# Attention as one pipeline of 24 tiles with 64x64 products, in a four-layer kernel on eight cores

### What does this kernel compute?

```python
# L0 and L3: 16 heads of 64, one shared key and value head, one null key and value
xn = layernorm(x, g_in)
q = (xn @ Wq).reshape(b, n, H, DH).transpose(0, 2, 1, 3) * scale
k, v = xn @ Wkv, split in two; null_kv[0], null_kv[1] put in front
sim = einsum('bhid,bjd->bhij', q, k) + bias      # null column: null_attn_bias
sim = where(causal or mask, neg, sim)
out = einsum('bhij,bjd->bhid', softmax(sim), v)
x = x + layernorm(out.reshape(b, n, H * DH) @ Wo, g_out)
# L1: the same, q and k are l2-normalised and scaled first; the bias is the result of
# a small network over the relative positions
# L2: x = x + moe(x): 8 experts of 128, the best 2 of each token, leaky gate times up, plus a
# shared expert of 256 (run as two more chunks)
```

### What was edited?

- The 24 attention tiles run as one pipeline. Projections are made for pairs of tiles (256 tokens, twelve matmuls of 256 columns where six of 512 stood) and placed in every step; the norm of `x` is made tile by tile, five tiles ahead.
- Scores: `kBD` is gone. Each head and sequence has its own product of 64 rows by 64 columns by 64, on one quarter of the array, 32 a tile instead of 16. The mask is written into PSUM ahead of them by four bf16 products of 64x64 with 512 columns.
- Values: `vBD` is gone, four products of 64x64 with 512 columns a tile instead of two of 128x128 with 512.
- The transposition of `kvt` is now a plain f32 product with a slice of the identity, on keys and values that stand there twice.
- Each inverse root is one `pow` on GpSimd. `y` is normalised by ScalarE as it leaves PSUM, multiplied by `gout` and added to `x` by GpSimd; VectorE keeps only the statistics.
- The exponentials are written to a buffer of their own (`ex`). The null column holds the null bias, and the bias is no longer lessened by it.
- In the experts the leaky gate is one ScalarE function, so that a VectorE maximum over 512 columns goes from each of the 20 chunks. The expert weights are loaded and split earlier, in the steps of L1.
- Each of the last tiles is stored by itself.

```diff
@@ TensorE
...
+            def scores(s):
+                m, t = divmod(s, 2)
+                if s == 0:
+                    pe.wait_ge(mask_ready, 1)
+                if s == NT:
+                    pe.wait_ge(mask_ready, 2)
+                if s == MOE_TILES:
+                    pe.wait_ge(hid_ready, NG * NCH)
+                if s:
+                    pe.wait_ge(scores_used, 2 * s)
+                for b in range(SEQ):
+                    for r in range(2):
+                        row, k = slice(r * S, (r + 1) * S), slot_head(b, r)
+                        mask = maskb[row, mask_of[layer(s)], s % NT, :].unsqueeze(1).to_broadcast([S, NP, S])
+                        nc.tensor.matmul(sc_ps[b * S:(b + 1) * S, k], sequence[row, b, :], mask,
+                                         start=True, stop=False, skip_group_check=True)
+                if t == 0:
+                    for bank, count in queries_freed(m):
+                        pe.wait_ge(item_free[bank], count)
+                    if cosine(s):
+                        wait_freed("kT", m)
+                    else:
+                        pe.wait_ge(keys_ready, m + 1 if s < NT else m - NT // 2 + 1)
+                for n in range(NP):
                     for b in range(SEQ):
+                        at = t * P + b * S
+                        for r in range(2):
+                            row, k = slice(r * S, (r + 1) * S), slot_head(b, r)
+                            keys = kU[row, m % 2, at:at + S] if r or cosine(s) else kvT[row, m % 2, t * SEQ + b, 0, :]
+                            last = nc.tensor.matmul(sc_ps[b * S:(b + 1) * S, k, n, :], qT[row, m % 2, n, at:at + S],
+                                                    keys, start=False, stop=(n == NP - 1),
+                                                    skip_group_check=True)
                 last.then_inc(scores_done, 1)
...
+            def values(s):
+                m, t = divmod(s, 2)
+                if t == 0:
+                    wait_freed("kvt", m)
+                pe.wait_ge(prT_ready, 2 * s + 2)
+                if s:
+                    pe.wait_ge(oT_ready, 2 * s)
+                if s == MOE_TILES:
+                    pe.wait_ge(moe_done, 2 * NG)
+                for b in range(SEQ):
+                    for r in range(2):
+                        row, c = slice(r * S, (r + 1) * S), slot_head(b, r)
+                        last = nc.tensor.matmul(pv_ps[c * DH:(c + 1) * DH, b, :], vD[row, m % 3, t * SEQ + b, :],
+                                                prT[row, :, b * S:(b + 1) * S], start=True, stop=True, skip_group_check=True)
+                    last.then_inc(pv_done, 1)
...
+            def step(s):
+                if due(s - 2, s):
+                    values(s - 2)
+                scores(s)
+                if due(s - 1, s):
+                    probs_transposed(s - 1)
+                if due(s - 2, s):
+                    out_projection(s - 2)
+                items(s)
...
@@ ScalarE
...
+            def take_y(s):
+                sa.wait_ge(y_normed, s + 1)
+                if s >= 2:
+                    sa.wait_ge(x_done, s - 1)
+                at = s % 2
+                nc.scalar.activation(yt[:, at, :], y_bank(s), ACT.Identity, bias=y_shift[:, at:at + 1], scale=y_rstd[:, at:at + 1]
+                                     ).then_inc(y_taken, 1)
...
-                nc.scalar.activation(act[c % 2], gate_ps[c % 2], ACT.Copy, scale=SLOPE).then_inc(act_ready, 1)
+                nc.scalar.activation(act[c % 2], gate_ps[c % 2], ACT.Prelu, alpha=SLOPE).then_inc(act_ready, 1)
...
@@ GpSimd
...
+            def y_norm(s):
+                at = s % 2
+                pool.wait_ge(y_stats_done, s + 1)
+                if s >= 2:
+                    pool.wait_ge(y_taken, s - 1)
+                linked(ts(y_var[:, at:at + 1], y_mv[:, at, 1:2], EPS, None, ALU.add))
+                linked(tt(y_rstd[:, at:at + 1], y_var[:, at:at + 1], minus_half[:, 0:1], ALU.pow))
+                ts(y_shift[:, at:at + 1], y_mv[:, at, 0:1], y_rstd[:, at:at + 1], -1.0, ALU.mult, ALU.mult).then_inc(y_normed, 1)
+            def finish_y(s):
+                pool.wait_ge(y_taken, s + 1)
+                if s % NT == 0:
+                    pool.wait_ge(w_rest_landed[layer(s)], REST_LOADS)
+                linked(tt(yt[:, s % 2, :], yt[:, s % 2, :], W[layer(s)]["gout"], ALU.mult))
+                tt(x_of(s), x_of(s), yt[:, s % 2, :], ALU.add).then_inc(x_done, 1)
+            def shift(s, k):
+                pool.wait_ge(max_ready, 2 * s + k + 1)
+                if s:
+                    pool.wait_ge(pr_ready, 2 * (s - 1) + k + 1)
+                tt(ex[:, k], sc[:, k], mx[:, k].unsqueeze(2).to_broadcast([P, NP, S + 1]), ALU.subtract).then_inc(shifted, 1)
+            def normalise(s, k):
+                pool.wait_ge(rc_ready, 2 * s + k + 1)
+                if s and k == 0:
+                    pool.wait_ge(prT_done, 2 * s)
+                if s == MOE_TILES and k == 0:
                     pool.wait_ge(down_done, NG * NCH)
+                tt(pr[:, :, k, :], ex[:, k, :, 0:S], rc[:, k].unsqueeze(2).to_broadcast([P, NP, S]), ALU.mult).then_inc(pr_ready, 1)
...
+            def query_norms(m, n):
+                wait_freed("qs", m, n)
+                chunks = slice(n * NP // 2, (n + 1) * NP // 2)
+                half = minus_half[:, 0:2 * NP].rearrange("p (t k c) -> p t k c", t=2, k=2)
+                for t in range(2):
+                    last = tt(qr[:, m % 2, t, :, chunks], q_sum[:, m % 2, t, :, chunks], half[:, t], ALU.pow)
+                last.then_inc(qr_ready, 1)
...
@@ VectorE
...
-            def rsqrt(n, result, between=()):
-                v, r, s = rs_in[:, 0:n], rs_a[:, 0:n], rs_b[:, 0:n]
-                others = list(between)
-                def then(ins):
-                    own.add(ins)
-                    if others:
-                        others.pop(0)()
-                    own.wait()
-                then(ts(r.bitcast(I32), v.bitcast(I32), 1, None, ALU.logical_shift_right))
-                then(ts(s.bitcast(I32), r.bitcast(I32), -1.0, RSQRT_MAGIC, ALU.mult, ALU.add))
-                for step in range(3):
-                    then(tt(r, s, s, ALU.mult))
-                    then(stt(r, r, -0.5, v, ALU.mult, ALU.mult))
-                    then(stt(s if step < 2 else result, r, 1.5, s, ALU.add, ALU.mult))
-                for other in others:
-                    other()
...
+            def score_max(s, k):
+                m, t = divmod(s, 2)
+                first = s % NT == 0 and k == 0
+                ve.wait_ge(scores_done, s + 1)
+                if cosine(s):
+                    if t == 0 and k == 0:
+                        ve.wait_ge(qr_ready, 2 * (m - NT // 2) + 2)
+                    linked(tt(sc_ps[:, k], sc_ps[:, k], qr[:, m % 2, t, k].unsqueeze(2).to_broadcast([P, NP, S]), ALU.mult))
+                if first:
+                    ve.wait_ge(causal_ready, 2 * (s // NT + 1))
+                    ve.wait_ge(null_ready, 4 * (s // NT + 1))
+                if s:
+                    ve.wait_ge(shifted, 2 * (s - 1) + k + 1)
+                tt(sc[:, k, :, 0:S], sc_ps[:, k], W[layer(s)]["bias"][:, k], ALU.add).then_inc(scores_used, 1)
+                ve.wait_ge(scores_used, 2 * s + k + 1)
+                nc.vector.tensor_reduce(mx[:, k], sc[:, k], AX_X, ALU.max).then_inc(max_ready, 1)
+            def sums(s, k):
+                ve.wait_ge(exp_done, 2 * s + k + 1)
+                linked(nc.vector.tensor_reduce(den[:, k], ex[:, k], AX_X, ALU.add))
+                if s:
+                    ve.wait_ge(pr_ready, 2 * (s - 1) + k + 1)
+                nc.vector.reciprocal(rc[:, k], den[:, k]).then_inc(rc_ready, 1)
...
-                linked(tt(act[c % 2], gate_ps[c % 2], act[c % 2], ALU.max))
```

More of the change, by code:

```diff
@@ L69 @@
[L69 to L84, removed]
@@ L120, in follows_late, with layer, cosine, schedule @@
-def follows_late(u):
-    return before(u) is not None and late(u - 1)
-FILL_TILE = TPG + 1
+LAYERS = ["L0", "L1", "L3"]
+TILES = len(LAYERS) * NT
+MOE_TILES = 2 * NT
+PAIRS = TILES // 2
+LAST = TILES - 1
+def layer(s):
+    return LAYERS[s // NT]
+def cosine(s):
+    return layer(s) == "L1"
+PRO, MOE, END = -1, MOE_TILES - 2 + 100, MOE_TILES - 2 + 101
+def schedule():
+    plan = {PRO: [("xT", 0, 0), ("kv", 0, 0), ("q", 0, 0), ("kvt", 0, 0), ("q", 0, 1), ("q", 0, 2), ("q", 0, 3)],
+            0: [("xT", 1, 0), ("kv", 1, 0), ("q", 1, 0), ("kvt", 1, 0), ("q", 1, 1), ("q", 1, 2), ("pos", 0, 0)]}
+    for m in range(2, MOE_TILES // 2):
+        plan[2 * m - 3] = [("xT", m, 0), ("q", m - 1, 3), ("kv", m, 0), ("q", m, 0)]
+        if cosine(2 * m - 2):
+            plan[2 * m - 3] += [("qs", m - 1, 1)]
+        plan[2 * m - 3] += [("kvt", m, 0)]
+        plan[2 * m - 2] = [("q", m, 1)] + ([("kT", m, 0)] if cosine(2 * m) else []) + [("q", m, 2)]
+        if cosine(2 * m):
+            plan[2 * m - 2] += [("qs", m, 0)]
+    plan[1] += [("pos", 1, 0)]
```

(233 more changed lines are left out.)

1659 lines of the change are left out of this document (673 added, 986 removed).

### What does the profiler show before the change?

The page is one execution under the profiler, slowest core; times in us unless marked ns, Lnnn a source line. Parts: engine busy times, 40 slices in busy tenths (PEclk is TensorE's granted clock), DMA queues, the critical chain, the costliest instruction groups (busy, mean ns, idle before and its releaser), DMA issues.

```text
span 489.4 us, 7341 instructions; the slowest of 8 cores (481.9 to 489.4 us)
## 1 busy us (share of the span) xinstructions
PE 431.3 (88%) x2574; PEld 328.1 (67%) x2574; DVE 373.2 (76%) x859; ACT 214.7 (44%) x384; POOL 204.1 (42%) x255
## 2 busy tenths in 40 slices
PE   4697989897599876979876989999999999999884
PEld 4476767575388654569655757887788877776653
DVE  5657788999776899676899977897876535568975
ACT  1554453543555332565443422423254475554340
POOL 8008665565430753540665600030000218778630
PEclk9988998999799999789998999999999999999998
DMA  5461100510000007400000001700000000000010
GB/s 151 119 142 46 64 1 1 105 37 1 1 1 1 0 1 207 116 1 1 0 2 0 0 1 41 198 1 1 2 0 1 0 1 0 3 1 0 2 53 33
DMA packets 26868, 16.39 MB, mean 33 GB/s; under 512 B 12984, under 2 KB 26064, under 8 KB 26832
## 3 DMA queue, kind: packets, MB, share of 16 engines
q1 hardware_dynamic: 26832, 15.93, 12.1%
HBM read 14.87 MB, written 1.06 MB: 33 GB/s over the span
## 4 chain that ended last, share of the span: by engine, by line
PE 46%; DVE 33%; SPq 5%; issue 5%; POOL 4%; ACT 4%; DMA 2%; DVEq 0%; POOLq 0%
PE pair_ps L638 6%; PE prT_ps L835 5%; PE proj_ps L638 5%; PE scores_ps L835 5%; PE y_ps L710 4%; PE pair_ps L692 4%; DVE den L1694 4%; DVE rs_a L1437 4%; PE pair_ps L864 3%; PE scores_ps L666 3%; PE y_ps L864 3%; DVE y_sb L1569 3%; DVE X L1597 3%; DVE rs_a L1436 3%; DVE sc L1674 2%
## 5 line engine op out<-in xcount | busy, mean ns | idle before, releaser
L1333 POOL TENSOR_TENSOR sc<-sc,mx 128x520 f32<-128x520 f32 x48 | 51.6, 1076 | 106.9 <-DVE mx L1684 106.9
L692 PE MATMUL pair_ps<-prT,vBD 128*128 128x512 f32 x96 | 55.5, 661 | 13.0 <-ACT oT L1054 7.5
L666 PEld LDWEIGHTS scores_ps<-kBD,qT 128*64 128x64 f32 x768 | 42.1, 139 | 29.2 <-issue 26.8
L710 PE MATMUL y_ps<-wo_late,oT 128*128 128x256 f32 x240 | 55.9, 385 | 0.3 <-ACT oT L1054 0.3
L666 PE MATMUL scores_ps<-kBD,qT 128*64 128x128 f32 x768 | 53.1, 283 | 0.0
L1342 POOL TENSOR_TENSOR pr<-sc,rc 128x512 f32<-128x512 f32 x48 | 51.5, 1074 | 0.0
L1067 ACT ACTIVATE sc<-sc 128x520 f32<-128x520 f32 x48 | 30.2, 635 | 47.6 <-POOL sc L1333 47.5
L710 PEld LDWEIGHTS y_ps<-wo_late,oT 128*128 128x128 f32 x240 | 45.1, 193 | 7.5 <-issue 1.2
L1694 DVE TENSOR_REDUCE den<-sc 128x8 f32<-128x520 f32 x48 | 32.9, 686 | 16.4 <-ACT sc L1067 15.8
L1328 POOL MEMSET sc<- 128x8 f32 (+1 forms) x50 | 5.6, 112 | 92.1 <-PE y_ps L864 60.5
L1323 POOL TENSOR_TENSOR bm<-bias_late,mk 128x512 f32<-128x512 f32 x32 | 43.0, 1346 | 0.0
(11 more groups left out here) (319 smaller groups left out, 1014.8 us busy)
## 6 DMA issues: line engine op xcount, KB each, us to landing
wq_landing<-in_L_cond_Wq SPq DMA_DIRECT2D x3, 1024.0 KB, 7.1
X<-in_x SPq DMA_DIRECT2D x4, 256.0 KB, 4.9
wo_early<-in_L_cond_Wo SPq DMA_DIRECT2D x1, 1024.0 KB, 8.8
wo_late<-in_L_cond_Wout SPq DMA_DIRECT2D x1, 1024.0 KB, 7.4
wo_early<-in_L_cond_w_down SPq DMA_DIRECT2D x1, 1024.0 KB, 7.3
wq_landing<-in_L_cond_w_gate SPq DMA_DIRECT2D x2, 512.0 KB, 9.6
qT<-in_L_cond_w_up SPq DMA_DIRECT2D x2, 512.0 KB, 8.2
wo_late<-in_L_cond_Wo SPq DMA_DIRECT2D x1, 1024.0 KB, 7.3
```

The costliest lines, as they stand in the source:

```text
L666: last = nc.tensor.matmul(scores_ps[b * S:(b + 1) * S, 2 * n:2 * n + 2, :].rearrange("p h j -> p (h j)"), qT[:, par, n, t * P + b * S:t * ...
L692: nc.tensor.matmul(pv_ps, vBD[:, u % 2, t, b].rearrange("p h d -> p (h d)"), prT[:, :, b * S:(b + 1) * S], start=True, stop=True).then_inc ...
L710: last = nc.tensor.matmul(y_bank(tile), oT[:, tile % 2, n, :], w["wo"][:, n, :], start=(n == 0), stop=(n == NP - 1))
L1333: nc.gpsimd.tensor_tensor(sc[:, heads, :], sc[:, heads, :], mx[:, heads].unsqueeze(2).to_broadcast([P, HALF, S + 1]), ALU.subtract).then_i ...
```

### What were the times without the change?

| | before |
|---|---|
| median of 3 runs | 494.83 us (494.0 to 499.59) |
| span of the profiled execution, slowest core | 489.4 us (cores 481.9 to 489.4) |
| PE busy | 431.3 us, 88% |
| VectorE (DVE) busy | 373.2 us, 76% |
| ScalarE (ACT) busy | 214.7 us |
| GpSimd (POOL) busy | 204.1 us |
| chain that ended last | PE 46%, DVE 33%, SP queue 5%, issue 5%, POOL 4%, ACT 4% |
| mean granted TensorE clock of the cores | 0.958 to 0.972 |

### What happened to the run time?

The kernel now needs 5.0% more time.

The changed kernel takes 521.04 us (median of 4 runs, 517.04 to 522.59), the kernel before 496.16 us in the same comparison: a ratio of 1.050, 95% interval 1.042 to 1.059. Forecast was 468 us, so the direction was wrong.

What follows compares the result with a forecast made beforehand. TensorE, with gaps, was taken to bound the kernel: 495 - 36 (idle time) - 6 (clock) + 15 (TensorE's own work) = 468 us, 8 times in 10 between 443 and 498.

Steps and rivals of the forecast that it cites:

- the idle time of TensorE: Gaps from VectorE's root chains and a whole unit's norm go; of 58 us idle 22 stay: minus 36 us.
- GpSimd stays well below TensorE's load: Per tile, VectorE, ScalarE and GpSimd stay well below TensorE's load, so the new order should keep TensorE busy.
- A clock nearer to 1.0: Granted clock, 0.92 to 0.95 in the late blocks of L0 and L1, rises and gives back some 6 us.
- TensorE's own work: Scores, masks, values and transposition together add 0.6 us a tile, 15 us over 24 tiles.
- each tile's scores: From 32 records in 1.97 us to 64 at 0.05 us each, 3.2 us a tile: plus 1.2.
- the masks: Four overlapping mask products a tile cost about one bf16 product of 512 columns, 0.39 us.
- the values: Value products fall from 2.3 to 1.2 us a tile, eight records, four at a time: minus 1.1.
- the transposition of keys and values: Made as a product on TensorE, it adds 0.15 us a tile.
- quarters that don't overlap: Array quarters overlap no further than two do now: 59 us more over 24 tiles, less 42, about 512 us; slower overall 0.15.

### Why was the prediction wrong?

**The main cause.** The changed kernel took 521.0 us instead of 496.2, because TensorE waited longer for its next input: ScalarE and VectorE had that input behind the softmax of the tile in their queues, and the softmax's way through GpSimd had got longer, by the powers among other things. With the input moved ahead and multiplications in the place of the powers, which leaves the roots out, the kernel took 487.5 us (493.7 in its slowest execution), less than the 497.5 us or more of the kernel before beside it.

**The step that failed: the idle time of TensorE.** The prediction took the gaps for VectorE's root chains and the norm of a whole unit, and reckoned with 22 us of idle TensorE in place of 58, since both go, projections stand in every step, and the other engines are less loaded than TensorE. The profile after shows 96 us. Two things were wrong in it. First, the gaps were read too simply. These are TensorE's waits in the kernel before from 100 to 250 us, where it idles for 21 us (us in total, times, longest):

```profile
PE proj_ps L616 <- ACT xn L999: 5.2, 1, 5.2
PE pair_ps L692 <- ACT oT L1054: 4.0, 6, 1.0
PE pair_ps L616 <- ACT xn L999: 3.5, 1, 3.5
PE prT_ps L677 <- POOL pr L1342: 3.3, 4, 1.3
PE proj_ps L623 <- DVE xn L1631: 2.7, 1, 2.7
```

Only 11.4 us there (the three lines with `xn`) wait for a norm; nearly all the rest waits for results of the softmax's path. Second, and larger: TensorE's queue was filled evenly, but ScalarE and VectorE work through their queues in order too, and in each step they had the next pair's input behind the softmax of the same tile. For that they wait for GpSimd. So TensorE stood for up to 6.0 us ahead of the products of a pair, with these in its queue. With those items alone moved ahead of the exponentials and the sums, the kernel took 503.2 us instead of 521.0.

**A moved cost was taken as gone.** The prediction gave the power that replaces eleven VectorE instructions no price, as GpSimd stays well below TensorE's load (it was busy 204 of 489 us). A power takes 0.57 us on one column and 1.71 us on eight, and in GpSimd's queue the powers of the queries stand between a tile's maximum and its exponential, the one of `x` ahead of the next input. With multiplications in the place of the powers alone the kernel took 501.1 us. The multiplication and addition of `y`, 1.5 us a tile, stand in the same queue in the longest hole; what they cost was not tested.

**The clock went the other way.** A clock nearer to 1.0 was forecast, for 6 us of gain. The mean clock fell from 0.96 to 0.90: behind a hole of 6.0 us the granted clock was 0.50 for 12 us, that is 1.2 GHz of 2.4. With the holes filled by useless products the clock was 0.96 and the kernel took 506.1 us, so the lower clock accounts for some 15 us of the time. The Trainium skill, page "TensorE: Matmul & The Clock Gate", HAM oscillation, describes this of a kernel whose bursts are parted by waits for loads; by that page work behind each wait starts cold, and the trace agrees for the hole of 6.0 us, here a wait for ScalarE and VectorE. The clock is no cause by itself, as its fall stands behind the holes. The two edits above worked through shorter waits: with either alone the clock was 0.90 to 0.92, hardly above the changed kernel's 0.89 to 0.91, and TensorE stayed busy for 422 to 424 us but idled for 77 to 79 instead of 96.

**TensorE's own work: the sign was wrong, and this hid a part of the loss.** The prediction had each tile's scores grow from 2.0 to 3.2 us, and the sum of the change to TensorE at plus 15 us. All four quarters of the array work at once, and the scores took 1.0 us, the masks 0.4, the values 1.1 instead of 2.3. Only the transposition of keys and values cost more than the 0.15 us a tile that were forecast, some 0.4. The kernel with its holes filled has the clock of the kernel before, 0.96, and shows the sum: TensorE is busy for 440.8 us there, 47.7 of them with filler, so some 393 instead of 431, 38 us less. In the changed kernel it is busy for 425 us, and the 32 us between are the lower clock. Together the terms give the longer span: 38 us more idle, 38 less work, 32 for the clock, against minus 36, plus 15 and minus 6 in the forecast. The rival that was named for the slower side, quarters that don't overlap, was wrong, and that its 512 us came near the result is luck. Filling the holes gave back 15 us and not 32, since the time without work of the kernel's own, filler included, grew from 96 to 108 us.

**The start.** The first scores begin 14.7 us earlier, since the projections of two tiles stand ahead of them instead of four, and then TensorE stands for 20 us; VectorE waits 10 us of it for loads of the positional network, and the softmax and the next pair's input come only then. This is the largest hole, but it costs next to nothing: with that network moved behind the first tile the hole was 6.3 us and the kernel took 519.8 us.

**What stays open.** From tile 16 to the end the changed kernel takes 21 us longer, some 10 of them for projections that stood ahead of tile 16 before. The new order alone left tiles 16 to 23 at 77.1 us and the multiplications alone at 77.6, against 76.9; with both they took 72.5. The trace shows the same pattern there in another place: ScalarE takes `y` out of PSUM ahead of the values (`oT`) that the next output projection needs, and waits for GpSimd's norm of `y`. At the end TensorE stands for 1.9 and 2.8 us on `oT`, and the last two output projections take 5.3 and 5.4 us at a granted clock of 0.70, where the last one of the kernel before took 3.7. No experiment moved this, so what it costs is not shown.

### What carries over to other kernels?

Spreading work evenly over the steps of the busiest engine gains nothing, if the engines that hand it over have it behind a long chain in their own queues: for each item, follow the whole way back to TensorE, and put what feeds the next step ahead of what ends this one. A cost moved to an engine with room must be priced by its place in that engine's queue, not by the engine's busy share. And a hole in TensorE can be paid again at the lower clock: the one of 6.0 us cost 5.2 more behind it, but filling holes of some 49 us in all gave back 15. So price the hole and the clock apart, and fill a hole with useless products to measure the second; the products must stand ahead of the wait that makes the hole.

### What did the runs show of the hardware?

- 64 f32 records of 64x64x64 on the four quarters of the array started four at a time and took 0.98 us, 15 ns each; 32 records of 128x64 by 128 columns took 1.97 us before, 62 ns each.
- The power on GpSimd took 0.57 us for 128x1, 0.72 us for 128x2, 1.04 us for 128x4 and 1.71 us for 128x8 elements; a multiplication in its place took 0.19 us for 128x1 and 0.20 us for 128x8.
- Useless products in the waits made the kernel 15 us faster (521.0 to 506.1); with those of the projections put behind the waits instead, it was 8 us slower (529.0).
